# A depthwise convolution stage: fifteen taps on the DVE, ten on PE, the normalising pass on ScalarE, the product with W_gat behind the next convolution

**Profile.** One profiled execution on the slowest core, in us unless ns is written; L12 is line 12 of the kernel. 1 busy time (PEld: TensorE's weight loads), 2 busy tenths in 40 slices (PEclk: granted clock), 3 DMA queues, 4 the chain that ended last, 5 costly groups with the idle time before them and its releaser, 6 DMA issues. The chain is left out here.

```text
span 5674.5 us, 135250 instructions
## 1 busy us (share of the span) xinstructions
PE 4995.6 (88%) x44780; PEld 4157.5 (73%) x44780; DVE 4998.2 (88%) x10188; ACT 3326.1 (59%) x6416; POOL 1067.3 (19%) x1351
## 2 busy tenths in 40 slices
PE   6857999999999999999999989996899997788880
PEld 4536888888888888888888866664788885555570
DVE  6867999999999999999999989997699875777758
ACT  4437999999999999999999930000222221111110
POOL 0001121020201212102021111110000006788700
PEclk9978999999999999999999999998999998898995
DMA  4433122122231222312322112223211112111129
GB/s 135 138 126 82 61 92 78 68 95 66 79 90 66 86 78 76 93 64 76 90 77 75 69 53 93 93 93 96 93 48 46 48 59 77 23 20 23 20 84 347
DMA packets 337774, 464.85 MB, mean 82 GB/s; under 512 B 137744, under 2 KB 262336, under 8 KB 318432
## 3 DMA queue, kind: packets, MB, share of 16 engines
q1 hardware_dynamic: 275520, 384.95, 20.6%
q0 software_dynamic: 26304, 40.53, 3.7%
q10 hardware_dynamic: 35808, 37.59, 1.9%
HBM read 339.35 MB, written 123.62 MB: 82 GB/s over the span
## 5 line engine op out<-in xcount | busy, mean ns | idle before, releaser
L677 PE MATMUL att_turn<-att_ident,att_prob 128*128 128x128 f32 x10368 | 1782.4, 281 | 87.6 <-DVE att_pair L769 87.5
L753 DVE CUSTOM_DVE_ANT_0 att_prob<-att_score,att_mask 128x768 f32<-128x768 f32 x1728 | 1633.9, 946 | 81.0 <-PE att_score L664 35.4
L709 ACT ACTIVATE att_prob<-att_prob,att_neg_max 128x768 f32<-128x768 f32 x1728 | 1632.7, 945 | 81.8 <-DVE att_neg_max L762 59.8
L720 ACT ACTIVATE att_pair<-att_turn 128x384 f16<-128x384 f32 (+1 forms) x3456 | 1520.9, 497 | 28.4 <-PE att_turn L677 27.1
L769 DVE SCALAR_TENSOR_TENSOR att_pair<-att_turn,att_pair 128x384 f16<-128x384 f32 x2688 | 1399.9, 550 | 17.4 <-ACT att_pair L720 8.3
L677 PEld LDWEIGHTS att_turn<-att_ident,att_prob 128*128 128x128 f32 x10368 | 1158.4, 141 | 346.4 <-DVE att_pair L769 133.3
L646 PE MATMUL att_out_ps<-att_v,att_pair 128*128 128x65 f16 x16128 | 894.0, 193 | 21.5 <-POOL att_v L607 21.5
L664 PE MATMUL att_score<-att_k,att_q 128*128 128x512 f16 (+1 forms) x3456 | 851.0, 328 | 48.3 <-DMA att_k<-scr_k_parts 41.5
L646 PEld LDWEIGHTS att_out_ps<-att_v,att_pair 128*128 128x128 f16 x16128 | 825.3, 97 | 50.2 <-POOL att_v L607 21.7
L1469 ACT ACTIVATE gat_hidden<-gat_h_ps,gat_b 128x256 f32<-128x256 f32 x576 | 241.7, 471 | 992.6 <-PE gat_h_ps L1526 992.5
L640 PE MATMUL att_out_ps<-att_v_whole,att_pair 128*128 128x33 f32 x4608 | 580.2, 264 | 0.0
(11 more groups left out here) (233 smaller groups left out, 4590.8 us busy)
## 6 DMA issues: line engine op xcount, KB each, us to landing
att_mask<-in_mask SPq DMA_DIRECT2D x144, 1152.0 KB, 5.1
scr_y<-gat_y SPq DMA_DIRECT2D x144, 256.0 KB
gat_list_space<-scr_y SPq DMA_DIRECT2D x36, 1024.0 KB, 12.3
att_q<-scr_q_parts SPq DMA_DIRECT2D x384, 48.0 KB
att_k<-scr_k_parts SPq DMA_DIRECT2D x64, 288.0 KB
mix_win<-scr_v_pad SPq DMA_DIRECT2D x25, 576.0 KB, 4.1
mix_att<-scr_att_rows SPq DMA_DIRECT2D x25, 384.0 KB, 3.3
qkv_x_in<-in_x POOLq DMA_DIRECT2D x24, 384.0 KB, 5.9
```

Of the source, the lines that this page charges most:

```text
L677: last = pe.transpose(turn_ps[tj % T_RING][:, t * P:(t + 1) * P], prob[tb][:, t, tj * P:(tj + 1) * P], ident[:, :])
L709: act.activation(span, span, ACT.Exp, bias=neg_max[b % 2][:, t:t + 1], scale=-1.0)\
L720: act.activation(part[:, :], turn_ps[tj % T_RING][:, :GT], ACT.Identity, scale=P_SCALE)\
L753: dve.tensor_tensor_reduce(out=prob[b][:, t, part * KC:(part + 1) * KC], in0=score_ps[k % 2][:, :KC], in1=mask[t][:, part * KC:(part + 1) ...
```

**Starting point.**

| | before |
|---|---|
| median of 3 runs | 5673.72 us (5670.85 to 5676.84) |
| profiled execution | 5676.09 us, span 5674.5 us |
| PE busy over the span | 4995.6 us (88%) |
| DVE busy over the span | 4998.2 us (88%) |
| ACT busy over the span | 3326.1 us (59%) |
| POOL busy over the span | 1067.3 us (19%) |

**Task.**

```python
lepe = lax.conv_general_dilated(v, dw_w, window_strides=(1, 1), padding=((2, 2), (2, 2)),
                                feature_group_count=C, ...) + dw_b      # 5 x 5, depthwise
out = out + lepe                       # out: attention, (B, H, W, C)
x = x + (out @ Wo + bo)
t = (x - mean(x)) / sqrt(var(x) + 1e-5)                # over the 256 channels
h = (t @ W_gat).reshape(M, HEADS, NUM_EXPERTS)         # 16 columns
a_src = (h * att_src).sum(-1); a_dst = (h * att_dst).sum(-1)
```

**Change tried.** The taps of the two outer columns of the 5x5 window (all but tap 24) and the middle tap go to PE, ten in all; the DVE has the other fifteen. The DVE's last scale work (reciprocal, one Newton step, and a new product `shift` = -mean x rstd) moves in between its taps, after the seventh. The normalising pass itself goes to ScalarE as an activation with scale and bias. On PE the transposes stay ahead of the next convolution, and the product with W_gat (`heads`) moves behind it; so the DVE's `features` moves behind the join. Stores of nodes get semaphores of their own.

```diff
--- before.py
+++ after.py
@@ -792,10 +792,11 @@

     TAPS = 25

-    PE_TAPS = [17] + [q for q in range(14, TAPS) if q != 17]
-
-    DVE_TAPS = [2] + [q for q in range(14) if q != 2]
-    EARLY = 3
+
+    PE_TAPS = [12] + [q for q in range(TAPS) if q % 5 in (0, 4) and q != 24]
+
+    DVE_TAPS = [2] + [q for q in range(TAPS) if q != 2 and q not in PE_TAPS]
+    EARLY, ROOT = 3, 7
     WIN = (GR + 4) * W
     NP = len(PE_TAPS)

@@ -821,6 +822,7 @@
         mean_var = s.sb("mean_var", [P, TG, 2])
         rstd = s.sb("rstd", [P, TG])
         newton = s.sb("newton", [P, TG])
+        shift = s.sb("shift", [P, TG])
         eps = s.sb("eps", [P, 1])
         ident = s.sb("ident", [P, P])
         diag = s.sb("diag", [P, CC, NP, P])
@@ -849,12 +851,14 @@
         x2_ok = s.sem("x2_ok")
         stats_ok = s.sem("stats_ok")
         root_ok = s.sem("root_ok")
+        scales_ok = s.sem("scales_ok")
         norm_ok = s.sem("norm_ok")
         turn_done = s.sem("turn_done")
         tT_ok = s.sem("tT_ok")
         h_done = s.sem("h_done")
         node_ok = s.sem("node_ok")
         stored = [s.sem(f"stored{i}") for i in range(2)]
+        nodes_stored = [s.sem(f"nodes_stored{i}") for i in range(2)]
         dve_s = s.sem("dve_s")
         passed = s.sem("passed")

@@ -929,15 +933,22 @@

             def store_nodes(g, par):
                 act.wait_ge(node_ok, g + 1)
-                act.dma_start(node_v[g], node[par][:, :, :]).then_inc(stored[par], 16)
+                act.dma_start(node_v[g], node[par][:, :, :]).then_inc(nodes_stored[par], 16)

             def one(g, i, par, first):
                 if not first:
                     turn(g - 1, 1 - par)
                 act.wait_ge(x2_ok, g + 1)
                 act.dma_start(x2_v[g], x2[par][:, :, :]).then_inc(stored[par], 16)
+                if not first:
+
+                    act.wait_ge(norm_ok, TG * g)
                 act.wait_ge(stats_ok, g + 1)
                 act.activation(rstd[:, :], mean_var[:, :, 1], ACT.Sqrt, bias=eps[:, :]).then_inc(root_ok, 1)
+                act.wait_ge(scales_ok, g + 1)
+                for t in range(TG):
+                    act.activation(x_norm[:, t, :], x2[par][:, t, :], ACT.Identity, bias=shift[:, t:t + 1],
+                                   scale=rstd[:, t:t + 1]).then_inc(norm_ok, 1)
                 if not first:
                     store_nodes(g - 1, 1 - par)

@@ -947,7 +958,8 @@

             pairs(act, one, close)
             for par in range(2):
-                act.wait_ge(stored[par], 48 * NG // 2)
+                act.wait_ge(stored[par], 32 * NG // 2)
+                act.wait_ge(nodes_stored[par], 16 + 16 * NG // 2)

         @block.tensor
         def _(pe):
@@ -968,12 +980,17 @@
                 last.then_inc(conv_done, 1)

             def turn(g, par):
-                pe.wait_ge(norm_ok, g + 1)
+                pe.wait_ge(norm_ok, TG * g + TG)
                 for t in range(TG):
                     for m in range(CC):
                         last = pe.transpose(t_ps[:, m, t * P:(t + 1) * P], x_norm[:, t, m * P:(m + 1) * P], ident[:, :])
                 last.then_inc(turn_done, 1)
+
+            def heads(g, par, first):
                 pe.wait_ge(tT_ok, 2 * g + 2)
+                if not first:
+
+                    pe.wait_ge(node_ok, g)
                 for t in range(TG):
                     for k in range(CC):
                         last = pe.matmul(h_ps[:, t, :], tT[par][:, k, t * P:(t + 1) * P], w_gat[:, k, :],
@@ -993,17 +1010,25 @@
                 if not first:
                     turn(g - 1, 1 - par)
                 conv(g + 1, i + par, 1 - par)
+                if not first:
+                    heads(g - 1, 1 - par, isinstance(g, int) and g == 1)

             pe.wait_ge(const_ok, 1)
             pe.wait_ge(const_in, 16 * NCONST)
             conv(0, 0, 0)
-            pairs(pe, one, lambda: turn(NG - 1, 1))
+            def close():
+                turn(NG - 1, 1)
+                heads(NG - 1, 1, False)
+
+            pairs(pe, one, close)

         @block.vector
         def _(dve):
             step = Steps(dve, dve_s)
             dve.sem_inc(in_free, 2)
             dve.sem_inc(x_free, 2)
+            for k in range(2):
+                dve.sem_inc(nodes_stored[k], 16)
             dve.wait_ge(const_in, 16 * NCONST)
             dve.wait_ge(ident_ok, 2)
             for m in range(CC):
@@ -1034,17 +1059,30 @@
                 step.wait()
                 add_taps(par, DVE_TAPS[1:EARLY])

-            def end_mix(g, par):
-
-                add_taps(par, DVE_TAPS[EARLY:])
+            def scales(g):
+
+                dve.wait_ge(root_ok, g + 1)
+                reciprocal_root(dve, step, rstd, mean_var[:, :, 1], newton, LN_EPS)
+                step(dve.scalar_tensor_tensor(out=shift[:, :], in0=mean_var[:, :, 0], scalar=-1.0, in1=rstd[:, :],
+                                              op0=ALU.mult, op1=ALU.mult))
+                dve.sem_inc(scales_ok, 1)
+
+            def end_mix(g, par, inner=None):
+
+
+                add_taps(par, DVE_TAPS[EARLY:ROOT])
+                if inner is not None:
+                    scales(inner)
+                add_taps(par, DVE_TAPS[ROOT:])
                 dve.wait_ge(conv_done, g + 1)
                 for m in range(CC):
                     dve.tensor_tensor(yT[par][:, m, :], conv_ps[m][:, :GT], acc[:, m, :], ALU.add).then_inc(yT_ok, 1)
                 dve.wait_ge(yT_ok, 2 * g + 2)
                 dve.sem_inc(in_free, 1)

-            def features(g, par):
-
+            def features(g, i, par):
+
+                dve.wait_ge(nodes_stored[par], 16 * i + 16)
                 dve.wait_ge(h_done, g + 1)
                 dve.tensor_copy(node[par][:, :, 0:HF], h_ps[:, :, :])
                 for k in range(2):
@@ -1059,7 +1097,7 @@
             end_mix(0, 0)
             MIX = step.n
             FEATURES = 2
-            PER = MIX + 2 * TG + 5 + FEATURES
+            PER = MIX + 2 * TG + 6 + FEATURES

             def one(g, i, par, first):
                 step.start, step.n = MIX + g * PER - (0 if first else FEATURES), 0
@@ -1067,26 +1105,20 @@
                 dve.wait_ge(o_done, g + 1)
                 dve.wait_ge(x_res_ok, g + 1)
                 if not (isinstance(i, int) and i == 0):
-                    dve.wait_ge(stored[par], 48 * i)
+                    dve.wait_ge(stored[par], 32 * i)
                 dve.tensor_tensor(x2[par][:, :, :], o_ps[:, 0:TG, :], x_res[par][:, :, :], ALU.add).then_inc(x2_ok, 1)
                 dve.wait_ge(x2_ok, g + 1)
                 dve.sem_inc(x_free, 1)
                 layernorm_stats(dve, step, x2[par], stats, mean_var, TG, passed)
                 dve.sem_inc(stats_ok, 1)
+                end_mix(g + 1, 1 - par, g)
                 if not first:
-                    features(g - 1, 1 - par)
-                end_mix(g + 1, 1 - par)
-                dve.wait_ge(root_ok, g + 1)
-                reciprocal_root(dve, step, rstd, mean_var[:, :, 1], newton, LN_EPS)
-                for t in range(TG):
-                    last = dve.tensor_scalar(x_norm[:, t, :], x2[par][:, t, :], mean_var[:, t, 0:1],
-                                             rstd[:, t:t + 1], ALU.subtract, ALU.mult)
-                last.then_inc(norm_ok, 1)
+                    features(g - 1, i - 1 + par, 1 - par)
                 assert step.n == PER - (FEATURES if first else 0)

             def close():
                 step.start, step.n = MIX + NG * PER - FEATURES, 0
-                features(NG - 1, 1)
+                features(NG - 1, NG // 2 - 1, 1)

             pairs(dve, one, close)
 
```

**After the run.** About level: a run takes 0.23% more time than it did.

The changed kernel takes 5687.19 us (median of 14 runs, 5680.6 to 5690.39), the kernel before 5673.92 us beside it: a ratio of 1.0023, 95% interval 1.0015 to 1.0031. It is 13 us slower, where a gain was forecast, and lies 0.2 us above the forecast range of 5653 to 5687.

What follows compares the result with a forecast made beforehand. The prediction took the DVE to set each convolution round: -7 us over 24 rounds, -4 at the stage's end, +1 for a tap ahead of the first round, +3 for PE's clock, about -7: 5667 us, range 5653 to 5687.

Steps and rivals of the forecast that it cites:

- The first two steps: Convolution stage: PE's round shrinks, with two of 22 products gone and W_gat's product moved behind the convolution; DVE then sets the round.
- The sum of the DVE's round: Convolution stage, each round: 24.0 - 1.0 - 1.06 + 1.2 + 0.3 = 23.5 us; counted as 0.3 us, 24 times: -7 us.
- The scale work between the taps: DVE's round: the shift and one more drain add an estimated 0.3 us.
- the wait for the product with Wo: DVE waiting on PE, slowed after idling: about 0.5 us per round possible, a quarter counted, +3 us.
- The tap itself: DVE's round: one more tap for two halves adds 2 x 0.59 = 1.2 us.
- the lost wait: DVE's round: its wait for PE's convolution, about 1.0 us, goes.
- the moved normalising pass: DVE's round: the normalising pass leaves the DVE, saving 1.06 us.
- the strongest way to a slower kernel: Wo product wholly at low clock, wait 1.2 us a round, 24 rounds 0.7 us longer, tail's gain lost: 5688 us; slower 0.21.
- The stage's end: End of the convolution stage: PE no longer waits 3.32 us for the last normalised tile; counted -4 us.

**Why the prediction was wrong.**

The prediction said: PE's round shrinks, the DVE then sets the round, and its own sum falls from 24.0 to 23.5 us, or by 0.3 us on the mean, so that the kernel gains about 7 us. The first two steps held. The sum of the DVE's round failed: it takes 24.1 us, 0.35 more than the 23.8 of before, and 24 rounds cost 8.3 us where a gain of 7 was forecast. Two terms of the forecast were too small. The scale work between the taps (the shift and one more drain) was put at 0.3 us a round and took 0.62, and the wait for the product with Wo was counted at 3 us in all and took 12.9. The tap itself, the lost wait and the moved normalising pass (1.06 us forecast, 25.4 us in 24 rounds measured) were priced about rightly. So the mechanism was right and two sizes were off: with them the round does not shrink. Besides, the last stage, which the sum leaves as it was, took 7.3 us more in the profiled run; that part is not explained.

**The main cause of the slowdown is the tap that was moved to the DVE, the engine which the rest of the change makes the limit.** With that one tap back on PE and all else as changed, the kernel took 5656.0 us instead of 5687.2: 31 us less, and 18 less than the kernel before. The rounds fell from 579.6 to 552.7 us, 1.1 us each, about the two tap halves of 0.53 us that left the DVE; the wait for the product with Wo fell by 0.2 us a round as well. In the kernel before the same split costs less, since there the DVE stood still about 1 us a round for PE's convolution (23.4 us in all), and the tap fills that wait: put into the kernel before alone, it took 5678.7 us. In six of the rounds of that run GpSimd's addition held no tap and the round was 1.8 us shorter than its neighbours; without this luck the price would have been some 16 us by an estimate from these rounds, and not 5.

| time, us | taps 11 on PE, 14 on the DVE | taps 10 on PE, 15 on the DVE |
|---|---|---|
| rest as before | 5673.9 | 5678.7 |
| rest as changed | 5656.0 | 5687.2 |

(The two kernels with 11 taps on PE don't give it the same taps.) So the reordering is a gain, the tap turns it into a loss, and PE, which the tap relieves, has nothing to do with the time that it wins: in the changed kernel it waits 93.2 us for the 24 joins, 3.9 us for each on the mean (30.8 us in the kernel before).

Term by term, in the DVE's round:

- **The tap**, forecast at 2 x 0.59 = 1.2 us, costs 1.0 to 1.1. The 0.59 was a mean of 13.06 us over 22 tap halves, and held a stall.
- **The stall beside GpSimd's addition** has no term of its own in the sum; it sits unnamed in the 24.0 us. In the kernel before one tap half a round lasts up to 2211 ns instead of 597, in the changed kernel the Newton step 1440 ns instead of 161:

```profile
L138 DVE TENSOR_TENSOR mix_newton<-mix_rstd x24: 162/1440/1581, 3372.1 to 3928.7; 128x3 f32<-128x3 f32 x24
```

  It is not new, and so not the difference by itself; what changed is what it costs. Without the addition the kernel before gains 8 us, since the DVE then waits longer for PE (51.5 us instead of 23.4), and the changed kernel 24.5 us: 5665.7 against 5662.7. So the loss needs the stall as well as the tap: with neither stall the two kernels are 3 us apart, which their intervals don't tell from nothing. It is the same rule as with the tap: what a limit hides becomes a price when the limit moves. The Trainium skill ("SBUF — State Buffer", section "Who interferes with whom") says that a DVE instruction with two SBUF inputs and a GpSimd instruction that reads SBUF exclude each other, and that the later one blocks until the first is done. The trace agrees: the step ended at 3614.48, GpSimd's addition at 3614.45, and without the addition the step takes 0.16 us.
- **The shift and one drain, forecast at 0.3 us, took 0.62.** The shift itself takes 0.16 us. But moving work between the taps makes new hand-overs, at which the DVE stands still, most often behind its own operation before: 7.2 us between the join and the features, 3.8 between the shift and the taps behind it, 2.9 at the loop's end, 1.7 between the statistics and the taps and 1.0 ahead of the scales, 16.6 us in 24 rounds. In the old order the like places cost 5.5 us: 3.5 between the join and the scales, 1.7 between the statistics and the features, 0.3 at the loop's end. The difference is 0.46 us a round.
The forecast named this as the strongest way to a slower kernel, and gave 5688 us for it (its own 0.7 us more in 24 rounds, without the gain at the stage's end, add up to about 5691). The time came out there by luck, not by this way: with PE kept at work by 16 matmuls a round that do nothing useful, the product ran at 379 ns a matmul again, the wait fell to 3.7 us, and the kernel still took 5687.8 us. Only 3.6 of the 9.2 us showed in the rounds (579.6 to 576.0), since GpSimd's addition then met taps and held them longer (5.82 us for eight halves instead of 4.27).

Outside the rounds:

- **The stage's end** was to gain 4 us and gained 2.1. PE has turned the last tile early (3936.86), but ScalarE first issues the store of the features of the tile before, which waits for the DVE, and takes the turned tile only at 3941.32:

```profile
3936.86 0.85 PE L986 MATMUL mix_t_ps<-mix_ident,mix_x_norm 128*128 128x128 f32 x6
...
3941.32 0.87 ACT L930 ACTIVATE mix_tT<-mix_t_ps 128x384 f32<-128x384 f32 x2 [10.01 <-DVE mix_node L1092]
```

- **The last stage**, which the change doesn't touch, is 7.3 us longer in the profiled run. 4.7 us lie between the last accumulation and the last sum ahead of the gates (99.7 and 104.4 us), where PE stops 2.86 us for no releaser that the profile shows and then runs its next product slower. With PE's code padded to its old length this stop was gone, but that kernel took 5687.6 us all the same, and in the eight profiles the stretch does not follow the stop, so neither its cause nor its share in the measured 13 us is shown. Another 2.0 us lie in the loop of gathers and accumulations, which took between 677.6 and 681.2 us in the eight profiles and proves nothing. The whole stage took 1728.1 to 1738.1 us in them with the same code, the kernel before standing low with 1730.8 and the changed one highest. How the rest of the 13 us divides between these stays open.

**What to carry to other kernels.**

Before work is moved from one engine to another, draw up the round of each engine as it will be after the other parts of the change: here two engines stood within 1 us of each other, the reordering moved the limit to the DVE, and 1.1 us of taps put onto that engine turned a gain of 18 us into a loss of 13. Anything that the old limit hid (a stall beside another engine, a hand-over between two operations) goes into that sum, and the price of one operation is taken from a stretch without a stall, not from a mean. An engine that is relieved beyond need can also make others wait: here PE's granted clock fell while it stood idle, and the DVE waited 12.9 us for the slower product, though taking most of that wait away did not change the time.

**What the runs showed of the hardware that was not expected.**

- One GpSimd addition on 128 x 768 elements, 1.8 to 2.8 us long, holds a DVE operation on three elements per partition for 1.3 us. No more than one DVE operation a round is held, and which one goes with when the tile's load lands: the Newton step in the changed kernel, a tap in most rounds of the one with filler matmuls and in the kernel before.
- It can also go the other way. In the kernel before with the new split of the taps, the same addition lasted 10.4 to 11.3 us in six rounds: it ended 1.7 us after the last of the taps that ran meanwhile, and none of them was held. Why it was so in these rounds and not in the others is not known.
- The granted clock makes two lengths of the same round. In the kernel before without GpSimd's addition, 16 rounds took 24.04 us and six 22.35, PE doing the same work. In the window of one short round it stood at 1.00 throughout:

```profile
3612.83:3635.18 22.35, 20.27 (x86) 14.02 (x86) 20.46 (x51) 1.17 (x3) 0.76 (x1) 1.00 0.30 98
```

  The first 22 matmuls of the convolution took 7.16 us in this round and 8.85 in one of the long ones: 1.7 us, which is the difference of the two lengths. In the kernel before, the convolution of a round of 24.04 us opens with a stretch of 3.7 us at 0.54; running that at 1.00 would save 3.7 x 0.46 = 1.7 us as well.
